# First down projection: a buffer of its own for S3, another order on VectorE, and the residual x added by an accumulating DMA

## The chip, the cores and the metric

One Trainium2 chip, 8 cores. Each core runs the same program on one batch element (4096 tokens of 1024 features) and the cores don't exchange data. The time is that of the slowest core in device microseconds (us). TensorE multiplies matrices (PE in the rows), VectorE (DVE) and ScalarE (ACT) work on elements, GpSimd (POOL) does elementwise work too and issues DMAs through a software queue, and SyncE (SP) only issues DMAs, in program order: a wait before one of them holds back all that stand behind it.

## The reference

Two layers. Each normalizes x, runs a recurrence s over it, computes a feed-forward part g and adds s * silu(g) to x. The stretch of interest is the second half of layer 0:

```python
xn = _layernorm(x, axis=-1)
s = _L0_attn_ref(xn, ...)                  # a linear recurrence over the tokens
h = gelu(xn @ ternary(W1).T + b1)          # [4096, 4096]
g = silu(h @ ternary(W2).T + b2)           # the first down projection
x = x + s * g                              # written to x1, read by layer 1
```

Layer 1 does the same with another recurrence, whose projections begin with a layer norm of x1.

## The kernel before

The program runs in five stages on every engine (a to e), each a list of instructions written out by hand in a fixed order and tied to the other engines by semaphores. Stage b is the down projection and the tail of the first recurrence; the change is in it.

Stage b works on 16 pairs of token tiles (a tile is 128 tokens). For a pair p, h is 2 tiles by 2 halves of 2048 features, loaded from HBM into four buffers: bq[0], bq[1] (first tile, first and second half), bq[2] and bq3 (second tile; bq3 alternates between bq[3] and bq4). The output of a pair is four quarters of 128 x 512, called m = 4p to 4p+3, and Q stands for 4p in the code. Pair 0 is computed directly, 32 matmuls a quarter (`pe_b_first`). The others use a scheme of seven products of 16 matmuls in place of eight (`pe_b_pair`), each into one of the banks X, Y, Z: X with bq[0]; Z with S1 and T1; X again with S2 and T2; Y with bq[1]; X with S3 and T3; Z with S4; X with bq3 and T4. Here S1 = bq[2] + bq3, S2 = S1 - bq[0], S3 = bq[0] - bq[2] (which overwrites bq[2]) and S4 = bq[1] - S2 are made by VectorE for each pair (`dve_b_hs`, parts 1 to 4), and T1 to T4 are sums of blocks of W2, made once; T3 overwrites a block of W2a after pair 0 (`dve_b_t3`, four quarters).

Between the products ScalarE copies X and Z out into gs[q] (`act_b_copy`), VectorE adds the next product to it (`dve_b_add`), ScalarE applies silu. TensorE also transposes the recurrence's output sv for a quarter m into a bank (`pe_b_trans`), and VectorE multiplies gs by it (`dve_b_gs`): this is s * g. Then comes the residual (`pool_b_x`): GpSimd adds gs to a slot of x,

```python
e.tensor_add(xr[m % 3][:], xr[m % 3][:], gs[out_q(m)][:]).then_inc(pool_x, 1)
```

and at once issues the write of that slot to x1. SP loads x for quarter m into slot m % 3 after the write of m - 3 has landed (`sp_b_x`, semaphore d_xo).

The recurrence's tail runs beside it, for 8 heads per block of 4 tiles: SP loads gva and sv (`sp_b_gv`, `sp_b_sv`, 1 MB each), VectorE scans gva into rda (`dve_b_1`), GpSimd takes differences of rda (`pool_b_rd`), ScalarE takes exponentials and a logarithm (`act_b_a`, `act_b_2`), VectorE scales sv by gva (`dve_b_m`, "m" below) and scans it (`dve_b_3`). In the last pairs the next stage's first layer norms (`dve_c_ln`, loads of xc, and `pool_c_r` for the reciprocal roots on GpSimd) are woven in by `dve_b_c`, `sp_b_c` and `pool_b_c`.

The order of each engine within a pair stands in `dve_b`, `pool_b`, `sp_b`, `pe_b_pair` and `act_b`.

Of the kernel before, what the change touches and what calls it, by code (L numbers as in the profile page):

```python
# [38 lines left out]
def build():  # L39
# [788 lines left out]

    def sp_b_x(e, m):
        if m < 3:  # L830
            e.wait_ge(dve_w2, 96)
        else:
            e.wait_ge(d_xo[m % 3], 16 * (m // 3))
        n, hf = out_tile(m)
        e.dma_start(out=xr[m % 3][:], in_=x[n * 128:(n + 1) * 128, hf * 512:(hf + 1) * 512]).then_inc(d_xr[m % 3], 16)
# [1434 lines left out]
```

## Time and profile before

| | us |
|---|---|
| median of 3 runs | 2870.37 |
| lowest and highest run | 2867.63, 3237.57 |
| profiled execution | 2873.37 |
| its span on the slowest core (7), and on the fastest (3) | 2871.8, 2856.3 |
| busy in the span: PE, DVE, ACT, POOL | 2713.8 (94%), 1755.1 (61%), 1215.3 (42%), 498.9 (17%) |
| stage b's down projection on core 7 | from 614.70 to 1096.43 |

The profiled execution is one run under the hardware profiler; its rows give times from the start of the span of core 7. A row of the timeline names start, length, engine, line of the code, operation and tiles, and in brackets how long the engine was idle before it and what ended that. An engine that isn't the bottleneck may be idle at no cost. The fp8 operands of T and W2a are printed as fp8e4, the activations as bf16.

### The profile page before, as it was taken

The page shows a single profiled execution, that of the slowest core. Times are in us where ns is not written, and L with a number is a line of the kernel's source. Part 1 is how long each engine was busy: PE and PEld are TensorE (multiplying, and loading weights), DVE is VectorE, ACT ScalarE, POOL GpSimd, SP SyncE. Part 2 cuts the span into 40 slices and gives each one's busy share as a digit, 9 for nine tenths or more (in the row PEclk, how much of TensorE's full clock was granted, in tenths as well). Part 3 has the DMA queues.
Part 4 walks back from the last instruction along what each step waited for, and adds up shares of the span by engine and source line. Part 5 has one row for each costly group of instructions (what it writes and reads, how often), then busy time and mean ns, then how long its engine had stood idle before and what let it go on. Part 6 is the DMA issues. An engine that isn't in the chain of part 4 may idle for free.

```text
span 2871.8 us, 40479 instructions; the slowest of 8 cores (2856.3 to 2871.8 us)
## 1 busy us (share of the span) xinstructions
PE 2713.8 (94%) x13654; PEld 1277.7 (44%) x13654; DVE 1755.1 (61%) x2783; ACT 1215.3 (42%) x1904; POOL 498.9 (17%) x477
## 2 busy tenths in 40 slices
PE   2589999999999988998999999999999999999998
PEld 1244444444444444444444444444444444444444
DVE  4844567588879863444443466666666637666666
ACT  4555555685657634334334333333433311221221
POOL 1001111135555542111110000000000012121111
PEclk9999999999999999999999999999999999999999
DMA  9378888557888767554433466644566564554543
GB/s 287 116 219 270 266 270 262 187 169 217 243 230 245 216 168 185 142 139 128 140 127 115 123 169 187 179 146 158 168 181 180 172 140 134 161 164 143 171 149 121
DMA packets 271033, 515.89 MB, mean 180 GB/s; under 512 B 24561, under 2 KB 149745, under 8 KB 267634
## 3 DMA queue, kind: packets, MB, share of 16 engines
q1 hardware_dynamic: 239442, 426.50, 47.2%
q0 software_dynamic: 31392, 86.80, 13.3%
q8 instruction: 117, 1.92, 0.3%
q14 instruction: 82, 0.67, 0.1%
HBM read 360.27 MB, written 185.20 MB: 190 GB/s over the span
## 4 chain that ended last, share of the span: by engine, by line
PE 74%; DMA 8%; DVE 7%; issue 4%; ACT 2%; SPq 2%; POOL 2%; DVEq 0%; POOLq 0%; ACTq 0%
PE ps L1711 12%; PE ps L1716 11%; PE ps L577 11%; PE ps L1958 9%; PE ps L1385 6%; PE ps L1994 6%; PE ps L1413 6%; PE ps L968 3%; DMA x<-xr 2%; DMA bq<-h 2%; SPq L461 2%; PE ps L1673 1%; POOL rda L875 1%; DMA xs<-xst 1%; PE ps L1677 1%
## 5 line engine op out<-in xcount | busy, mean ns | idle before, releaser
L577 PE MATMUL ps<-xnT,W1t 128*128 128x512 bf16 x2048 | 465.4, 383 | 16.5 <-DVE W1t L628 10.3
L577 PEld LDWEIGHTS ps<-xnT,W1t 128*128 128x128 fp8e4 x2048 | 201.7, 99 | 253.2 <-issue 30.1
L1799 DVE TENSOR_TENSOR hgs<-sg,ps 128x512 bf16<-128x512 bf16 x192 | 131.9, 688 | 293.0 <-PE ps L1716 187.8
L1857 ACT ACTIVATE sg<-ps 128x512 bf16<-128x512 f32 x192 | 111.7, 597 | 426.0 <-PE ps L1711 425.6
L769 ACT ACTIVATE hst<-ps,b1s 128x512 bf16<-128x512 f32 x256 | 173.0, 688 | 189.2 <-PE ps L577 189.1
L1385 PE MATMUL ps<-uT,wz 128*128 128x512 bf16 x1024 | 228.5, 382 | 0.0
L1413 PE MATMUL ps<-wx,uT 128*128 128x512 bf16 x1024 | 226.8, 381 | 0.0
L968 PE MATMUL ps<-W2a,bq 128*128 128x512 fp8e4 x960 | 217.0, 379 | 0.0
L1711 PE MATMUL ps<-xg,wga 128*128 128x512 bf16 x768 | 181.8, 379 | 3.7 <-ACT sg L1857 2.8
L1517 DVE TENSOR_TENSOR xst<-ps,bx 128x512 bf16<-128x512 f32 x128 | 86.8, 689 | 156.9 <-PE ps L1413 78.7
L1711 PE MATMUL ps<-xg,wgb 128*128 128x512 bf16 x768 | 181.7, 379 | 0.0
L1716 PE MATMUL ps<-xg,wua 128*128 128x512 bf16 x768 | 181.4, 379 | 0.0
L1716 PE MATMUL ps<-xg,wub 128*128 128x512 bf16 x768 | 181.4, 379 | 0.0
L1958 PE MATMUL ps<-wda,hq 128*128 128x512 bf16 x720 | 160.3, 379 | 0.0
L1925 POOL TENSOR_TENSOR xv<-xv,bo 128x1024 f32<-128x1024 f32 x32 | 84.4, 2648 | 411.2 <-ACT xv L2154 411.0
L1413 PEld LDWEIGHTS ps<-wx,uT 128*128 128x128 bf16 x1024 | 100.0, 98 | 118.6 <-issue 2.6
L1385 PEld LDWEIGHTS ps<-uT,wz 128*128 128x128 bf16 x1024 | 99.7, 99 | 117.7 <-issue 3.1
L875 POOL TENSOR_TENSOR rda<-rda 128x512 f32<-128x512 f32 x64 | 118.6, 1872 | 172.9 <-DVE rda L1083 101.4
L1532 ACT ACTIVATE uT<-ps,bet,gam 128x128 bf16<-128x128 bf16 x256 | 92.6, 471 | 128.2 <-PE ps L1356 128.2
L2162 ACT ACTIVATE gx<-ps 128x512 f32<-128x512 f32 x45 | 26.9, 597 | 272.4 <-PE ps L1958 272.4
L968 PEld LDWEIGHTS ps<-W2a,bq 128*128 128x128 bf16 x960 | 93.8, 98 | 106.1
L1562 ACT ACTIVATE zst<-ps,bz 128x512 bf16<-128x512 f32 x128 | 87.0, 693 | 109.6 <-PE ps L1385 108.6
(265 smaller groups left out, 4396.1 us busy)
## 6 DMA issues: line engine op xcount, KB each, us to landing
h<-hst SPq DMA_DIRECT2D x128, 256.0 KB, 3.9
wst<-W2T POOLq DMA_DIRECT2D x64, 512.0 KB, 6.9
bq<-h SPq DMA_DIRECT2D x64, 512.0 KB, 8.2
gt<-thx SPq DMA_DIRECT2D x56, 512.0 KB, 4.1
hg<-hgs SPq DMA_DIRECT2D x48, 512.0 KB, 3.6
hq<-hg SPq DMA_DIRECT2D x64, 384.0 KB, 3.2
xt<-x SPq DMA_DIRECT2D x32, 512.0 KB, 7.3
wbp<-W1T SPq DMA_DIRECT2D x16, 1024.0 KB, 28.2
```

The costliest lines, as they stand in the source:

```text
L577: i = e.matmul(psum[fbank(n)][:], W1t[dc][:, ft * 128:(ft + 1) * 128], xnT[b % 2][:, dc, :], start=(dc == 0), stop=(dc == 7))
L769: e.activation(hst[p % 4][:, :, ft % 2, :], psum[fbank(n)].rearrange("p (c t) -> p c t", t=128), AF.Gelu, bias=b1s[:, ft:ft + 1])._wait_ge ...
L875: e.tensor_sub(R[:, 0:512], R[:, 1:513], R[:, 0:512]).then_inc(pool_rd, 1)
L968: t = e.matmul(P[:], A[:, f, :], B[:, f, :], start=(first and f == 0), stop=(stop and f == 15), skip_group_check=not first)
L1385: i = e.matmul(P[:], wz[dc][:, s * 128:(s + 1) * 128], U[:, dc, :], start=(dc == 0), stop=(dc == 7))
L1413: i = e.matmul(P[:], U[:, dc, tt * 128:(tt + 1) * 128], wx[dc][:, fb * 512:(fb + 1) * 512], start=(dc == 0), stop=(dc == 7))
L1711: t = e.matmul(psum[i % 2][:], wg[dc][:, ft * 128:(ft + 1) * 128], X[:, dc, :], start=(dc == 0), stop=(dc == 7))
L1716: t = e.matmul(psum[2 + i % 2][:], wu[dc][:, ft * 128:(ft + 1) * 128], X[:, dc, :], start=(dc == 0), stop=(dc == 7))
L1799: e.tensor_mul(hgs[j][:, :, ft % 4, :], sg[i % 2].rearrange("p (c t) -> p c t", t=128), psum[2 + i % 2].rearrange("p (c t) -> p c t", t=12 ...
L1857: e.activation(sg[i % 2][:], psum[i % 2][:], AF.Silu, scale=1.0 / 127.0)._wait_ge(pe_g, i + 1).then_inc(act_g, 1)
L1958: t = e.matmul(P[:], A[:, f, :], B(f), start=(first and f == 0), stop=(f == 11), skip_group_check=not first)
L1994: t = e.matmul(P[:], A[:, f, :], B(f), start=(first and f == 0), stop=(f == 7), skip_group_check=not first)
```

## The change

What it does, by engine:

- **Buffers.** S3 gets a buffer bS3 of its own (pairs 1 to 14), so that bq[2] may be loaded again once S3 is formed. The last quarter of x (m = 63) gets a slot of its own, xr3, loaded early.
- **Residual.** GpSimd no longer adds. It issues a DMA that adds gs to the slot xr[m % 3] (`accum_op=ALU.add`), and only after issuing the one for quarter m it waits for the one of m - 1 to land and issues the write of m - 1 to x1 (`pool_b_out`). ScalarE may overwrite gs[q] once the accumulation has landed (`x_added`); SP may load a slot again once the write has landed (`x_gone`).
- **T3.** Two of its four quarters are made by GpSimd (`pool_b_t3`), two by VectorE in pair 1.
- **VectorE.** One function for pairs 1 to 13 (`dve_b_pair`) and one for the last two (`dve_b_last`), in which the layer norms of the next stage are cut in three parts.
- **SP.** bq[0] and bq[2] are loaded together after a pair's first product; the loads of xc for the next stage come at other places. The load of bq[2] for pair 1 waits for the first 16 matmuls that read it (pe_half).
- One load of weights, wz[7], and the order of GpSimd's other DMAs move in pairs 14 and 15.

The diff, cut to its core (declarations and semaphore names left out):

```diff
@@ sp_b_h, sp_b_x
-                e.wait_ge(pe_dn, nd(p - 1, 4 if p == 1 else 5))
+                if p == 1:
+                    e.wait_ge(pe_half, HALFB + 1)
+                else:
+                    e.wait_ge(dve_bh, 4 * (p - 2) + 3)
...
+    def xrm(m):
+        return xrb[3 if m == 63 else m % 3]
+    def x_there(m):
+        return (d_xr3, 80) if m == 63 else (d_xr[m % 3], 16 * (m // 3 + 1))
+    def x_gone(m):
+        return d_xo[m % 3], 32 * (m // 3 + 1)
+    def x_added(m):
+        return d_xo[m % 3], 32 * (m // 3) + 16
...
-            e.wait_ge(d_xo[m % 3], 16 * (m // 3))
+            e.wait_ge(*x_gone(m - 3))
...
-        if Q == 58:
-            e.wait_ge(dve_r3, 64)
+        if Q == 56:
+            e.wait_ge(dve_rm, 64)
             sp_c_load(e, 0)
             sp_c_load(e, 1)
-        if Q in (59, 60, 61, 62):
-            sp_c_load(e, Q - 57)
+        if Q in (57, 59, 61, 62):
+            sp_c_load(e, {57: 2, 59: 3, 61: 4, 62: 5}[Q])
@@ pool_b_x, pool_b
-        e.wait_ge(d_xr[m % 3], 16 * (m // 3 + 1))
+        e.wait_ge(*x_there(m))
         e.wait_ge(dve_gs, m + 1)
-        e.tensor_add(xr[m % 3][:], xr[m % 3][:], gs[out_q(m)][:]).then_inc(pool_x, 1)
+        if m == 63:
+            e.wait_ge(*x_gone(60))
+        e.dma_start(out=xrm(m)[:], in_=gs[out_q(m)][:], accum_op=ALU.add).then_inc(x_added(m)[0], 16)
+        if m:
+            pool_b_out(e, m - 1)
+
+    def pool_b_out(e, m):
         n, hf = out_tile(m)
-        e.wait_ge(pool_x, m + 1)
-        e.dma_start(out=x1_d[...], in_=xr[m % 3][:]).then_inc(d_xo[m % 3], 16)
+        e.wait_ge(*x_added(m))
+        e.dma_start(out=x1_d[...], in_=xrm(m)[:]).then_inc(x_gone(m)[0], 16)
...
+    def pool_b_t3(e, i):
+        sl = slice(4 * i, 4 * i + 4)
+        e.wait_ge(pe_dn, 3)
+        e.tensor_sub(W2a[:, sl, 512:1024], W2a[:, 16:32, 512:1024][:, sl, :], W2a[:, sl, 512:1024], saturate=False).then_inc(pool_t3, 1)
@@ dve_b_hs
-            e.tensor_sub(bq[2][:], bq[0][:], bq[2][:])._wait_ge(dve_bh, c + 1).then_inc(dve_bh, 1)
+            if 2 <= p < 15:
+                e.wait_ge(pe_dn, nd(p - 1, 5))
+            S3 = bS3 if p < 15 else bq[2]
+            e.tensor_sub(S3[:], bq[0][:], bq[2][:])._wait_ge(dve_bh, c + 1).then_inc(dve_bh, 1)
@@ act_b_free
-            e.wait_ge(pool_x, out_m(p - 1, q) + 1)
+            e.wait_ge(*x_added(out_m(p - 1, q)))
@@ new
+    def dve_b_last(e):
+        dve_b_hs(e, 14, (3,))
+        dve_b_3(e, 55)
+        dve_b_gs(e, 55)
+        dve_b_3(e, 56)
+        dve_b_add(e, 14, 0)
+        dve_b_hs(e, 14, (4,))
+        dve_b_3(e, 57)
+        dve_b_gs(e, 56)
+        dve_c_ln(e, 0, (1,))
+        dve_b_add(e, 14, 1)
+        dve_b_gs(e, 57)
+        dve_c_ln(e, 0, (2,))
+        dve_b_add(e, 14, 2)
...
```

**VectorE, from the last add of pair 2 to S3 of pair 3.** The names: L1118 adds a product to gs, L1112 multiplies gs by the recurrence, L1064, L1069 and L1071 form S1, S2 and S3, L1094 is m, L1083 and L1086 belong to the scan into rda, L1102 to that of sv. Before:

```order
L1118 TENSOR_TENSOR gs_146<-gs_146,ps 128x512
L1112 TENSOR_TENSOR gs_145<-gs_145,ps 128x512
L1112 TENSOR_TENSOR gs_148<-gs_148,ps 128x512
L1064 TENSOR_TENSOR bS_159<-bq_155,bq_157 128x2048
L1094 SCALAR_TENSOR_TENSOR sv_149<-gva,sv_149 128x512 x4
L1112 TENSOR_TENSOR gs_146<-gs_146,ps 128x512
L1069 TENSOR_TENSOR bS_160<-bS_159,bq_153 128x2048
L1112 TENSOR_TENSOR gs_147<-gs_147,ps 128x512
L1071 TENSOR_TENSOR bq_155<-bq_153,bq_155 128x2048
```

In the new kernel the lines are L1177 (add), L1171 (multiply), L1120, L1125, L1130 (S1, S2, S3), L1153 (m), L1161 (scan of sv):

```order
L1177 TENSOR_TENSOR gs_146<-gs_146,ps 128x512
L1153 SCALAR_TENSOR_TENSOR sv_149<-gva,sv_149 128x512 x4
L1171 TENSOR_TENSOR gs_145<-gs_145,ps 128x512
L1171 TENSOR_TENSOR gs_148<-gs_148,ps 128x512
L1120 TENSOR_TENSOR bS_161<-bq_156,bq_158 128x2048
L1171 TENSOR_TENSOR gs_146<-gs_146,ps 128x512
L1125 TENSOR_TENSOR bS_162<-bS_161,bq_154 128x2048
L1130 TENSOR_TENSOR bS_159<-bq_154,bq_156 128x2048
L1161 SCALAR_TENSOR_TENSOR sv_149<-rda,sv_150,sv_149 128x512
L1171 TENSOR_TENSOR gs_147<-gs_147,ps 128x512
L1161 SCALAR_TENSOR_TENSOR sv_149<-rda,sv_150,sv_149 128x512
```

m has moved ahead of the two multiplications and of S1, S3 goes to bS3 (the name bS_159), and the fourth quarter's multiplication stands behind the next scan of sv in place of before S3.

**GpSimd, one pair (from the differences of rda to the weights wz).** L880 is the addition, L883 the write of x1. Before:

```order
L875 TENSOR_TENSOR rda<-rda 128x512 x2
L880 TENSOR_TENSOR xr_142<-xr_142,gs_145 128x512
L883 DMA x<-xr_142 128x512
L880 TENSOR_TENSOR xr_143<-xr_143,gs_148 128x512
L883 DMA x<-xr_143 128x512
L880 TENSOR_TENSOR xr_144<-xr_144,gs_146 128x512
L883 DMA x<-xr_144 128x512
L875 TENSOR_TENSOR rda<-rda 128x512 x2
L880 TENSOR_TENSOR xr_142<-xr_142,gs_147 128x512
L883 DMA x<-xr_142 128x512
L887 DMA wz_166<-Win 128x2048
L888 DMA wz_166<-Win 128x136
```

In the new kernel L908 is the difference, L915 the accumulating DMA, L922 the write of the quarter before:

```order
L908 TENSOR_TENSOR rda<-rda 128x512 x2
L915 DMA xr_144<-gs_145 128x512
L922 DMA x<-xr_143 128x512
L915 DMA xr_142<-gs_148 128x512
L922 DMA x<-xr_144 128x512
L915 DMA xr_143<-gs_146 128x512
L922 DMA x<-xr_142 128x512
L908 TENSOR_TENSOR rda<-rda 128x512 x2
L915 DMA xr_144<-gs_147 128x512
L922 DMA x<-xr_143 128x512
L926 DMA wz_166<-Win 128x2048
L927 DMA wz_166<-Win 128x136
```

Every addition has become a DMA, and a write now names the slot of the quarter before: it stands behind the next quarter's accumulation.

**SP, one pair.** L835 (now L865) loads x, L782 (now L790) gva, L788 (now L796) sv, L827 (now L838) a buffer of h. Before:

```order
L827 DMA bq_157<-h 128x2048
L835 DMA xr_143<-x 128x512
L788 DMA sv_150<-gt 128x4x512
L827 DMA bq_153<-h 128x2048
L835 DMA xr_144<-x 128x512
L835 DMA xr_142<-x 128x512
L827 DMA bq_155<-h 128x2048
L827 DMA bq_154<-h 128x2048
L835 DMA xr_143<-x 128x512
```

Changed:

```order
L838 DMA bq_158<-h 128x2048
L865 DMA xr_143<-x 128x512
L796 DMA sv_150<-gt 128x4x512
L838 DMA bq_154<-h 128x2048
L838 DMA bq_156<-h 128x2048
L865 DMA xr_144<-x 128x512
L865 DMA xr_142<-x 128x512
L838 DMA bq_155<-h 128x2048
L865 DMA xr_143<-x 128x512
```

The load of bq[2] (bq_155, now bq_156) stands right behind that of bq[0] (bq_153, now bq_154) and ahead of two loads of x.


## Rows read from the trace of the kernel before

**Rows 1.** Busy times of stretches, core 7: stretch, length, busy (count), granted clock, DMA share.

```profile
645.89:680.97 35.08, 29.90 (x132) 13.53 (x130) 31.06 (x28) 18.22 (x29) 15.06 (x13) 0.90 0.76 218
680.97:1021.51 340.54, 326.78 (x1562) 154.40 (x1561) 288.69 (x321) 223.86 (x348) 197.20 (x157) 0.99 0.81 230
1021.51:1062.87 41.36, 30.85 (x148) 14.59 (x146) 26.37 (x37) 7.32 (x12) 14.63 (x16) 0.88 0.55 150
1062.87:1096.43 33.56, 30.37 (x185) 15.87 (x182) 18.73 (x38) 15.27 (x39) 14.38 (x19) 1.00 0.85 181
```

**Rows 2.** Timeline of TensorE: start, length, line, tiles, [idle before, releaser].

```profile
655.60 6.54 PE L968 MATMUL ps<-T,bS 128*128 128x512 fp8e4 x16 [5.18 <-DVE bS L1064]
...
700.66 0.63 PE L940 MATMUL ps<-idf,sv 128*128 128x128 f32 x4 [0.49 <-DVE sv L1102]
...
708.46 3.62 PE L968 MATMUL ps<-W2a,bq 128*128 128x512 fp8e4 x16
...
735.27 3.62 PE L968 MATMUL ps<-W2a,bq 128*128 128x512 fp8e4 x16
...
742.57 5.30 PE L968 MATMUL ps<-T,bS 128*128 128x512 fp8e4 x16 [2.78 <-DVE bS L1064]
```

**Rows 3.** Waits of TensorE from 600 to 1120: total, times, longest.

```profile
PE ps L940 <- DVE gs L1112: 11.5, 2, 10.0
PE ps L968 <- DVE bS L1064: 10.9, 4, 5.2
PE ps L940 <- DVE sv L1102: 8.3, 7, 2.3
PE ps L1356 <- DVE ub L1445: 7.5, 1, 7.5
```

**Rows 4.** Timeline of VectorE in pairs 1 to 3 and at the stage's end.

```profile
643.44 10.17 DVE L1051 TENSOR_TENSOR W2a<-W2a 128x2048 fp8e4<-128x2048 fp8e4 x4
...
691.56 3.91 DVE L1102 TENSOR_TENSOR_SCAN sv<-rda,sv,sv 128x512 f32<-128x512 f32 x2
...
698.05 2.46 DVE L1102 TENSOR_TENSOR_SCAN sv<-rda,sv,sv 128x512 f32<-128x512 f32 x2
...
705.38 1.28 DVE L1112 TENSOR_TENSOR gs<-gs,ps 128x512 f32<-128x512 f32 x2
710.89 1.22 DVE L1064 TENSOR_TENSOR bS<-bq,bq 128x2048 bf16<-128x2048 bf16 x1 [4.24 <-DMA bq<-h]
712.04 2.49 DVE L1094 SCALAR_TENSOR_TENSOR sv<-gva,sv 128x512 f32<-128x512 f32 x4
...
1048.71 1.29 DVE L1429 BATCH_NORM_STATS2 sst<-xc 128x6 f32<-128x512 f32 x2 [7.09 <-DMA xc<-x]
...
1115.94 0.16 DVE L1434 TENSOR_TENSOR ssm<-smv,r_all 128x1 f32<-128x1 f32 x1 [13.06 <-POOL r_all L1336]
```

**Rows 5.** Waits of SP from 600 to 1120.

```profile
SPq L833 <- DMA x<-xr: 320.4, 51, 25.7
```

**Rows 6.** Timeline of SP in pair 3: issue of a load of sv.

```profile
716.64 0.66 SPq L788 DMA_DIRECT2D sv<-gt  x1
```

**Rows 7.** DMA view from 645 to 1046: count, KB each, median us to landing.

```profile
xr<-x SPq DMA_DIRECT2D x56, 256.0 KB, 5.2
...
gva<-gt SPq DMA_DIRECT2D x12, 1024.0 KB, 7.3
...
xc<-x SPq DMA_DIRECT2D x2, 512.0 KB, 7.7
```

**Rows 8.** The writes of x1 (L883) from 645 to 1046.

```profile
DMA to landing us min/median/max: 2.4/5.2/10.1
```

**Rows 9.** DMA view at 688.3: one write of x1 beside the big loads.

```profile
x<-xr POOLq DMA_DIRECT2D x1, 256.0 KB, 8.0
```

**Rows 10.** The loads of sv (L788) from 645 to 1046.

```profile
DMA to landing us min/median/max: 10.6/12.5/14.2
```

**Rows 11.** GpSimd's additions (L880) from 645 to 1046: ns min/median/max.

```profile
L880 POOL TENSOR_TENSOR xr<-xr,gs x54: 1253/1998/2191, 654.4 to 1030.8; 128x512 f32<-128x512 f32 x54
```

More of the change, by code:

```diff
@@ L284, in build @@
     XCB = 80
+    T3B = 8
+    HALFB = 2
     def pc(i):
@@ L922, in pool_b @@
                 pool_b_x(e, 4 * p + i)
-            pool_b_c(e, 4 * p + 3)
+                if p == 14 and i == 0:
+                    pool_c_r(e, 0)
+        pool_c_r(e, 1)
+        pool_b_x(e, 59)
+        e.wait_ge(pe_dn, nd(14, 5))
+        pool_b_wz(e, 7)
+        e.wait_ge(pe_dn, nd(15, 2))
+        pool_b_wx(e, (4, 5, 2))
+        pool_c_r(e, 2)
+        e.wait_ge(pe_dn, nd(15, 3))
+        pool_b_wx(e, (6, 7))
+        e.wait_ge(dve_bh, 4 * 14 + 4)
+        pool_b_wx(e, (3,))
+        pool_b_x(e, 60)
+        pool_c_r(e, 3)
+        pool_b_x(e, 61)
+        pool_b_x(e, 62)
         e.wait_ge(pe_dn, nd(15, 7))
@@ L1001, in pe_b_pair @@
             pe_c_trans(e, 2)
-        e.wait_ge(dve_t, 16)
+        e.wait_ge(dve_t, 14)
+        e.wait_ge(pool_t3, T3B + 2)
         e.wait_ge(dve_bh, 4 * (p - 1) + 3)
         e.wait_ge(act_cp, c + 3)
-        product(X, bq[2], W2a[:, 0:16, 512:1024], None, False, True)
+        product(X, bS3 if p < 15 else bq[2], W2a[:, 0:16, 512:1024], None, False, True)
         pe_b_trans(e, 4 * p + 1)
@@ L1138, in dve_b_first, with dve_b_pair @@
         dve_b_m(e, 3)
-        for i in range(4):
-            dve_b_t3(e, i)
+        dve_b_hs(e, 1, (1,))
         dve_b_gs(e, 2)
-        dve_b_hs(e, 1, (1, 2))
+        dve_b_hs(e, 1, (2,))
+    def dve_b_pair(e, p):
+        Q = 4 * p
+        dve_b_hs(e, p, (3,))
+        if p == 1:
+            dve_b_1(e, Q)
+            dve_b_t3(e, 0)
+            dve_b_t3(e, 1)
+        dve_b_3(e, Q - 1)
+        dve_b_gs(e, Q - 1)
+        dve_b_3(e, Q)
+        if p > 1:
+            dve_b_1(e, Q)
+        dve_b_add(e, p, 0)
+        dve_b_hs(e, p, (4,))
+        dve_b_3(e, Q + 1)
+        dve_b_add(e, p, 1)
+        dve_b_1(e, Q + 3)
+        dve_b_add(e, p, 2)
+        dve_b_m(e, Q + 3)
+        dve_b_gs(e, Q)
+        dve_b_gs(e, Q + 1)
+        dve_b_hs(e, p + 1, (1,))
+        dve_b_gs(e, Q + 2)
+        dve_b_hs(e, p + 1, (2,))
@@ new lines, in dve_b_last @@
+    def dve_b_last(e):
[12 more added lines that the diff above has]
+        dve_b_add(e, 14, 2)
+        dve_c_ln(e, 0, (3,))
+        dve_b_hs(e, 15, (1,))
+        dve_b_gs(e, 58)
+        dve_b_hs(e, 15, (2, 3))
+        dve_c_xt(e, 0)
+        dve_c_ln(e, 1, (1,))
+        dve_b_gs(e, 59)
+        dve_c_ln(e, 1, (2, 3))
+        dve_c_ln(e, 2, (1,))
+        dve_c_xt(e, 1)
+        dve_b_add(e, 15, 0)
+        dve_b_hs(e, 15, (4,))
+        dve_c_ln(e, 2, (2, 3))
+        dve_b_gs(e, 60)
+        dve_b_add(e, 15, 1)
+        dve_c_ln(e, 3, (1,))
+        dve_b_gs(e, 61)
+        dve_c_xt(e, 2)
+        dve_c_ln(e, 3, (2,))
+        dve_b_add(e, 15, 2)
+        dve_c_ln(e, 3, (3,))
+        dve_b_gs(e, 62)
+        dve_c_xt(e, 3)
+        dve_b_gs(e, 63)
@@ L1169, in dve_b @@
-        dve_b_gs(e, 63)
+        for p in range(1, 14):
+            dve_b_pair(e, p)
+        dve_b_last(e)
     def act_b_eps(e, Q):
```

106 lines of the change are left out of this document (43 added, 63 removed).

## The prediction

> **What bounds the kernel now.** I start from the busy times of the page, which the table above gives: TensorE works for 94% of the span, so the time is its work and its waits, and I look only for the waits. The busy times of stretches say where they are [rows 1]. The change touches the stretch from 645.89, where the first pair of the down projection begins, to 1118.77, where the next stage runs freely. A pair of token tiles without a stall takes 26.81 us (708.46 to 735.27, the starts of pairs 3 and 4) [rows 2]. Against that, pair 1 takes 35.08 (8.3 too many), pairs 2 to 13 take 340.54 (18.8 too many for twelve), pair 14 takes 41.36 (14.6) and pair 15 takes 33.56 (6.8, some of it transposes of the next stage). Behind pair 15 stands a wait of 7.5 [rows 3] and a slow stretch after it, some 9 in all.
>
> The waits by cause [rows 3] are all for VectorE: its products gs 11.5, its sums bS 10.9, its scans sv 8.3, its layer norm ub 7.5. The rest is the clock: the 16 matmuls after a wait of 5.18 take 6.54 us and those after one of 2.78 take 5.30, where 3.62 is usual [rows 2]; pair 1 has a granted clock of 0.90 [rows 1]. So what the change can win is these 57 us, 2.0% of 2870, less a wait of 0.49 that stays in every second pair, since the scan behind Y is longer than the product beside it [rows 2].
>
> Then I follow VectorE back through a pair [rows 4]: it multiplies two quarters at 705.38 and then waits 4.24 us for bq before it can form S1. That load is late because bq[2] comes free only with the fifth product, and because SP, in order, has stood at loads of x that wait for a write of x1: 320.4 us of SP's time [rows 5]. After such a wait VectorE brings S1 late and TensorE waits for it, 2.78 at 742.57 [rows 2].
>
> **The change part by part.** I count from a pair's start, its first product into X. TensorE's own work stays.
>
> Own buffer bS3. S3 no longer overwrites bq[2], whose load can follow that of bq[0] soon after the pair's start, some 20 us before VectorE wants it. The waits for bS in pairs 2 to 13 (2.78, 2.3 and smaller, all but the 5.2 of pair 1 in [rows 3]) go, with their slow clock. The scalings m now stand ahead of two multiplications, 2.49 us for the four [rows 4]: gs of a pair's first quarter comes that much later. TensorE doesn't read it, but the x ring does (below).
>
> T3 leaves the head of VectorE's list: 10.17 us at 643.44 [rows 4], behind which TensorE waits 5.18 and runs slow for 2.9 more [rows 2], 8.1 in all. What is late next: GpSimd makes half of T3 between x(1) and x(2). The trace has no such subtraction; by elements, an addition of 512 takes it 1.25 to 2.19 us [rows 11], so one of 2048 takes 5 to 9. I take 5, the low end, as these are bytes in place of floats, hence two from about 645 to 655. Only then is x(2) accumulated, landing 3 to 5 us later, near 660; then ScalarE copies, and its work up to the next copy, which X's third product awaits, is another 4 to 5 us: 665 against the 661.7 at which TensorE arrives. With 3 to 4 us of that and some stretching of VectorE beside GpSimd I keep **3 us of gain** in pair 1, between 0 and 8. The stretching: beside GpSimd's work two scans of VectorE take 3.91 us, without it 2.46 [rows 4], so 1.4 us for the addition's and subtractions' 4 or so. By that ratio T3 costs VectorE 3.7 us, about the slack that it has there. The Trainium skill ("SBUF — State Buffer", Who interferes with whom) says that a VectorE instruction with two SBUF inputs and a GpSimd instruction that reads SBUF block each other fully. By that rule T3 would cost VectorE up to its whole 10 us and pair 1 would gain nothing; the scans' rows speak for less.
>
> GpSimd's additions go, 54 of a median of 2.0 us [rows 11]. They are not on the path; they are worth perhaps 1 us per pair to VectorE, which then has more slack.
>
> **The x ring is the price.** The trace shows no accumulating DMA, so its landing A is bounded by the nearest rows, GpSimd's writes of 256 KB: 2.4 to 10.1, median 5.2 [rows 8], 8.0 beside the big loads [rows 9]. It stands for an addition that was done in 1.3 to 2.2. Besides, the write of quarter m is issued only after the accumulation of m+1, so a slot of xr comes free late, and two circles form. Call the end of gs(Q), the product of a pair's first quarter, 0.
>
> Circle 1, through TensorE: GpSimd issues the accumulation (0.15), the write of Q-1 at 0.7, landed after W; SP loads Q+2 (0.1), landed after L; accumulation of Q+2 (0.1), landed after A; ScalarE's copy 0.7, then X's third product. From that product's start to gs(Q) it is 8.8 us in the trace (the transposes behind it start at 700.66 after a wait of 0.49, so it began at 696.55; gs begins at 705.38) [rows 2, 4], plus 2.5 for m and 0.65 for itself: 11.95. With W 2.9 (near the low end of the writes, as nothing big flies then) and L 4.8 (under the median of 5.2 [rows 7]) the circle is 21.3 + A. Up to A = 5.5 it costs nothing, with 8.0 it costs 2.5 per pair, with 10.1 it costs 4.6.
>
> Circle 2, through SP: Q+2 is accumulated at 8.7; the write of Q+1 goes at 9.3 and lands after W'; only then does SP, in order, load x of the next pair's first quarter and then sv (0.1 and 0.45), landing after S; then m 2.5 and gs 0.65. The sum is 13.1 + W' + S. Now sv is issued 8.2 us into the pair (716.64) [rows 6] and used some 25 us after that; in the new kernel it is issued near 17 and used at 25. S is 12.5 in the median [rows 10], with gva and two bq beside it; gva itself, of the same 1 MB, takes 7.3 [rows 7]. In the new order sv flies without gva, so I take the middle, 9.9; W' 6.0, a little over the median. The circle is 29.0, against 26.81: **2.2 us per pair**. Its ends are 13.1 + 2.4 + 7.3 = 22.8 (nothing lost) and 13.1 + 10.1 + 14.2 = 37.4 (10.6 per pair).
>
> The Trainium skill ("Collectives: The Full Stack", The bandwidth ceiling) says that an add in the DMA engines needs two source reads, which halves its rate. If a write's shortest landing, 2.4, were moving data in half of its time, A would rise by 1.2, an estimate; circle 1 would stay the lesser one and the sum the same. No row here shows such a DMA.
>
> So in pairs 2 to 13 18.8 go and 12 x 2.2 = 26.4 come: **a loss of 7.6**.
>
> The end. In pair 14 TensorE waits 10.0 for gs [rows 3], because VectorE stands 7.09 us before the load of xc with its adds behind it [rows 4]. The new order multiplies quarter 56 first. What is late next: the loads of xc come after x(56), which waits for the write of quarter 53, near 17.8 in the pair; with 7.7 us of landing [rows 7] they are there past 25, VectorE asks at 20, and the add behind the norm's first part, which X4 awaits at 23.4, comes near 28: over 4 us, some 6 with the slow clock. In pair 15 the third tile's norm, cut into pieces between the adds, is 2 to 3 us later for TensorE than now. Of 21.4 of excess some 16 stay: **5 us of gain**. Behind pair 15 the norm of tile 4 waits for GpSimd until 1115.94, 13.06 us [rows 4], since GpSimd stands at x(63), whose load SP issues after the write of quarter 60. With its own buffer xr3 the load is out of that line; the accumulation still waits for that write, and GpSimd then for its landing: **4 us of gain** of some 9.
>
> The sum against the profiled execution, 2873.4 us (2871.8 and 1.6 around it): 3 - 7.6 + 5 + 4 = 4.4 less, 2869. That execution lies 3.0 above the median of the runs, so I predict **2866** us: no change, as 2%, 57 us, is about what a measurement of this kernel can tell.
>
> **The rivals.**
> The ring is hidden: cut apart, the transfers land in their quiet times (A up to 5.5, W' + S up to 13.7). For it: the shortest landings, and sv that now has 12 us to spare; against it: the DMA engines are already busy for 0.81 of pairs 2 to 13 [rows 1] and 14 MB are added there. Then only 0.5 in every second pair stays, 3 of 18.8: 15.8 + 12 = 28 less, 2843; with more at the end 2830.
>
> The ring binds hard (slower, the other side): the place is the load of sv behind the write of the quarter before; the price is 12 times what circle 2 exceeds 26.81 by. It decides once W' + S passes 16.3, where 12 x 2.57 eats all gains (18.8 + 12). With W' 8.0 and S 12.5, both rows of busy moments, the circle is 33.6, or 6.8 per pair: 82 - 31 = 51 slower, 2921; waits over 2.3 add slow clock, 1.7 each [rows 2]. Past 88 us of new waits it is over 2% slower.
>
> Nothing moves: VectorE and TensorE wait as long in other places, 2870. This lies inside the forecast's range and only the trace tells it apart.
>
> **How the numbers follow.** Forecast (1 to 3.5 us per pair, 2851 to 2882) 0.40, nothing moves 0.04, hidden (2830 to 2851) 0.26, slower within 2% (2882 to 2927) 0.19, slower by more 0.08; over 2% faster 0.03, since every wait would have to go. Within 2% is then 0.89. For 8 in 10 I leave out the two outer cases and the far part of the slower one: 2828 to 2915.
>
> **What would show it.** No wait for bS at S1T1, in pair 1 or later, and VectorE no longer waiting for bq. If circle 2 holds, VectorE waits for the load of sv before m in most pairs; if circle 1, TensorE waits at X's third product for ScalarE's copy, and ScalarE for GpSimd's queue. The pair's length in the middle of the stage tells all: 26.8 hidden, 29 forecast, 33 the slow rival. I am wrong if A lies far outside 2.4 to 10, if SP no longer waits for writes, or if pair 14 waits longer than now.

## The result, and the profile after

The changed kernel takes 2974.07 us in the median of 5 runs (lowest 2949.07), against 2870.37 before: **ratio 1.027, 95% interval 1.0246 to 1.0297**, by which it is some 78 us slower. Disturbed runs, of which there were several, are left out of all ratios; where too few others were left for an interval, the lowest run is given; the rows of experiment 9 are from a core of the undisturbed half of the chip.

The profiled execution has a span of 2947.5 us on its slowest core (2), 75.7 more than before. First the stretches of [rows 1], now pair 1, pairs 2 to 13, pair 14 and pair 15, with the same columns: length, busy time (count) of PE, PEld, DVE, ACT and POOL, granted clock, DMA share, GB/s.

```profile
642.13:675.48 33.35, 29.18 (x132) 13.35 (x130) 31.58 (x26) 18.21 (x29) 18.81 (x10) 0.90 0.59 185
675.48:1091.91 416.43, 353.28 (x1562) 159.87 (x1561) 262.10 (x324) 224.70 (x348) 134.63 (x156) 0.92 0.79 219
1091.91:1128.07 36.16, 30.75 (x147) 14.22 (x146) 21.00 (x31) 7.32 (x12) 10.05 (x14) 0.91 0.78 191
1128.07:1169.56 41.49, 33.59 (x186) 17.28 (x183) 19.77 (x43) 15.41 (x39) 14.50 (x21) 0.92 1.00 208
```

Pairs 2 to 13 take 416.43 where they took 340.54: the whole loss, 75.9, is there. It has two parts. The same 1562 matmuls are busy for 353.28 in place of 326.78, 26.5 more, at a clock of 0.92 in place of 0.99; the other 49.4 are waits. (Core 2 is the slowest; in the mean of the eight cores these pairs take 401.8 where they took 340.8.) The waits of TensorE from 600 to 1250 (as [rows 3]):

```profile
PE ps L1023 <- ACT gs L1299: 45.9, 11, 6.0
PE ps L1450 <- DVE ub L1539: 18.5, 5, 10.1
PE ps L1023 <- DMA bq<-h: 18.3, 9, 4.5
PE ps L1023 <- DVE bS L1120: 4.2, 1, 4.2
PE ps L1023 <- DVE gs L1177: 3.9, 1, 3.9
PE ps L993 <- DVE sv L1161: 0.5, 1, 0.5
```

The waits for bS are gone but for one in pair 1, and in their place stand ScalarE's copy into gs (L1299), 45.9 in 11 waits, and the loads of bq, 18.3 in 9. In pairs 2 to 13, in the mean of the cores, TensorE waits 40.6 for the copy and 14.0 for bq; before it waited there for neither. What the copy waits for shows in the timelines of one middle pair, 783.54 to 817.21. TensorE:

```profile
783.54 3.62 PE L1023 MATMUL ps<-W2a,bq 128*128 128x512 fp8e4 x16
...
803.13 6.46 PE L1023 MATMUL ps<-W2a,bS 128*128 128x512 fp8e4 x16 [3.85 <-ACT gs L1299]
...
817.21 3.62 PE L1023 MATMUL ps<-W2a,bq 128*128 128x512 fp8e4 x16
```

ScalarE's copy, and GpSimd's queue (accumulation of Q, write of Q-1, accumulation of Q+2, write of Q+1):

```profile
802.39 0.60 ACT L1299 ACTIVATE gs<-ps 128x512 f32<-128x512 f32 x1 [6.05 <-DMA xr<-gs]
```

```profile
784.78 0.89 POOL L915 DMA_DIRECT2D xr<-gs  x1 [3.52 <-DVE gs L1171]
785.37 0.86 POOL L922 DMA_DIRECT2D x<-xr  x1
...
793.13 0.85 POOL L915 DMA_DIRECT2D xr<-gs  x1 [3.87 <-DMA xr<-x]
793.68 0.85 POOL L922 DMA_DIRECT2D x<-xr  x1
```

SP's queue (x of Q+2, then of Q+3, gva, bq, then x of the next pair's first quarter, and sv):

```profile
788.99 0.33 SPq L865 DMA_DIRECT2D xr<-x  x1
...
792.20 0.33 SPq L865 DMA_DIRECT2D xr<-x  x1
792.72 0.38 SPq L790 DMA_DIRECT2D gva<-gt  x1
793.41 0.33 SPq L838 DMA_DIRECT2D bq<-h  x1
803.00 0.33 SPq L865 DMA_DIRECT2D xr<-x  x1
803.38 0.43 SPq L796 DMA_DIRECT2D sv<-gt  x1
```

VectorE, its m and its multiplications, first of pairs 2 and 3, then of this pair:

```profile
710.05 2.50 DVE L1153 SCALAR_TENSOR_TENSOR sv<-gva,sv 128x512 f32<-128x512 f32 x4 [4.53 <-DMA sv<-gt]
...
745.03 2.50 DVE L1153 SCALAR_TENSOR_TENSOR sv<-gva,sv 128x512 f32<-128x512 f32 x4 [5.14 <-DMA sv<-gt]
...
783.54 1.27 DVE L1171 TENSOR_TENSOR gs<-gs,ps 128x512 f32<-128x512 f32 x2
...
814.54 2.73 DVE L1153 SCALAR_TENSOR_TENSOR sv<-gva,sv 128x512 f32<-128x512 f32 x4 [0.34 <-DMA sv<-gt]
817.20 1.27 DVE L1171 TENSOR_TENSOR gs<-gs,ps 128x512 f32<-128x512 f32 x2
```

Both circles of the prediction can be read off. **Circle 1:** gs(Q) at 783.54; accumulation of Q 784.78; write of Q-1 785.37, landed by 788.99, when SP loads x for Q+2; once that is there, Q+2 is accumulated at 793.13; the DMA view gives this accumulation 9.2 us to landing,

```profile
xr<-gs POOLq DMA_DIRECT2D x1, 256.0 KB, 9.2
```

so the copy comes at 802.39 and X's third product at 803.13, 3.85 late and, after the wait, 2.84 longer than the usual 3.62. **Circle 2:** the write of Q+1 from 793.68 takes as long, so SP stands until 803.00; sv goes at 803.38 and is there at 814.5, where m has been waiting 0.34; gs at 817.20. Both circles are 33.66 long and close within 0.34 of each other. In pairs 2 and 3 circle 2 leads, with 4.53 and 5.14 of waiting for sv; later circle 1 does.

In eleven of the twelve pairs this accumulation of Q+2 takes 8.5 to 10.3 us and the write behind it 8.6 to 10.9. Both are issued within some two microseconds of gva and bq: SP issues gva behind x of Q+3, whose release comes just as x of Q+2 has landed. The accumulation of Q, issued when no such load is, takes 3.3 to 3.6 in every pair. From 645 to 1100 the landings (least, median, longest) of the accumulations are:

```profile
DMA to landing us min/median/max: 3.3/5.4/10.3
```

### The profile page after: what moved, and what is told of

It is laid out like the page before. It is cut to its first block, busy times and chain, and to the rows that moved or that the text cites. A ratio compares the mean times of both kernels' runs of the same rounds, so it can differ in the third digit from the quotient of the medians.

```text
span 2947.5 us, 40510 instructions; the slowest of 8 cores (2915.2 to 2947.5 us)
## 1 busy us (share of the span) xinstructions
PE 2741.0 (93%) x13654; PEld 1284.1 (44%) x13654; DVE 1721.7 (58%) x2781; ACT 1217.0 (41%) x1904; POOL 436.4 (15%) x479
## 3 DMA queue, kind: packets, MB, share of 16 engines
q0 software_dynamic: 40608, 103.58, 16.1%
## 4 chain that ended last, share of the span: by engine, by line
PE 75%; DMA 14%; DVE 4%; issue 2%; SPq 2%; ACT 2%; POOL 1%; DVEq 0%; POOLq 0%; ACTq 0%
PE ps L585 14%; PE ps L1807 11%; PE ps L1812 11%; PE ps L2054 9%; PE ps L1479 6%; PE ps L2090 6%; PE ps L1507 5%; DMA x<-xr 5%; PE ps L1023 3%; DMA xr<-gs 3%; DMA sv<-gt 2%; DMA xr<-x 2%; SPq L469 1%; DMA xs<-xst 1%; PE ps L1769 1%
## 5 line engine op out<-in xcount | busy, mean ns | idle before, releaser
L585 PE MATMUL ps<-xnT,W1t 128*128 128x512 bf16 x2048 | 463.9, 383 | 15.7 <-DVE W1t L636 10.3
L1023 PE MATMUL ps<-W2a,bq 128*128 128x512 fp8e4 x736 | 172.1, 388 | 18.3 <-DMA bq<-h 18.3
L908 POOL TENSOR_TENSOR rda<-rda 128x512 f32<-128x512 f32 x64 | 101.1, 1639 | 186.2 <-DVE rda L1142 114.7
L612 DVE TENSOR_SCALAR thx<-thx,par 128x512 f32<-128x512 f32 x56 | 27.3, 487 | 169.6 <-ACT thx L724 169.6
```

The lines of the kernel that those rows point to most:

```text
L585: i = e.matmul(psum[fbank(n)][:], W1t[dc][:, ft * 128:(ft + 1) * 128], xnT[b % 2][:, dc, :], start=(dc == 0), stop=(dc == 7))
L908: e.tensor_sub(R[:, 0:512], R[:, 1:513], R[:, 0:512]).then_inc(pool_rd, 1)
L1023: t = e.matmul(P[:], A[:, f, :], B[:, f, :], start=(first and f == 0), stop=(stop and f == 15), skip_group_check=not first)
```

## The experiments

Pairs 2 to 13 are the clearest measure, since the ends differ by their own causes. Each length is from one profiled execution; the mean is that of its eight cores (of four in 9), and so are TensorE's waits in these pairs, for ScalarE's copy and for the loads of bq.

| kernel | pairs 2 to 13, us (core) | mean | waits: copy, bq | whole, ratio to before |
|---|---|---|---|---|
| before | 339.9 (2), 340.5 (7) | 340.8 | 0, 0 | 1 |
| changed | 416.4 (2), 392.9 (7) | 401.8 | 40.6, 14.0 | 1.0271 (1.0246 to 1.0297) |
| 1 additions on GpSimd | 339.3 (2), 335.6 (7) | 337.4 | 0.6, 2.4 | 0.9960 (0.9947 to 0.9974) |
| 2 the same, writes late | 362.3 (2), 387.5 (7) | 371.1 | 0.2, 28.4 | 1.0004 (0.9971 to 1.0036) |
| 3 plain copy | 369.8 (2), 380.6 (7) | 372.5 | 16.1, 19.3 | 1.0118 (1.0094 to 1.0143) |
| 4 fourth slot | 357.9 (2), 360.8 (7) | 361.0 | 11.4, 15.3 | 1.0094 (1.0074 to 1.0114) |
| 5 fourth slot, plain copy | 347.5 (2), 344.9 (7) | 343.8 | 1.2, 11.1 | 0.9951 (0.9927 to 0.9975) |
| 6 m later | 380.8 (1) | 376.0 | 7.7, 28.2 | lowest 2906.27 |
| 7 fourth slot, m later | 352.5 (5), 342.3 (7) | 349.7 | 12.5, 5.3 | lowest 2889.11 |
| 8 write at once | 433.2 (7) | 432.2 | 77.8, 0 | 1.0428 (1.0400 to 1.0455) |
| 9 accumulation alone | 447.6 (2) | 447.9 | 0, 17.9 | lowest 3002.01 |
| 10 T3 earlier | 340.9 (6) | 336.3 | 0.7, 2.1 | 0.9957 (0.9940 to 0.9973) |
| 11 bq[2] behind x | 345.5 (1) | 342.8 | 0.5, 0 | 0.9971 (0.9959 to 0.9982) |
| 12 fourth slot, additions | 332.4 (2), 332.3 (3) | 332.3 | 0.3, 0 | lowest 2860.34 |

The ratios of 2, 5 and 7 must be read with care. The kernel before took about 2869 us in the runs beside the others, but 2897.27 (lowest 2881.66) beside these three, which ran on another chip: there, in most of its executions, one to three pairs of neighbouring cores took 2883 us or more, while the other cores stayed at 2854 to 2880. The traces of 2, 5 and 7 show nothing of the kind outside stage b: behind pair 15 their cores take 1761 to 1774 us, where those of experiment 1 take 1763 to 1771. So for these three the ratio flatters the kernel by up to 1%, and I compare times and the pairs' lengths.

**1. Additions on GpSimd.** Everything else of the change stays.

```diff
-        e.dma_start(out=xrm(m)[:], in_=gs[out_q(m)][:], accum_op=ALU.add).then_inc(x_added(m)[0], 16)
-        if m:
-            pool_b_out(e, m - 1)
+        e.tensor_add(xrm(m)[:], xrm(m)[:], gs[out_q(m)][:]).then_inc(pool_x, 1)
+        pool_b_out(e, m)
```

> The changed kernel, but GpSimd adds gs to x again and issues the write of the same quarter at once; buffers, T3, VectorE's and SP's new orders stay. Ring theory (the loss comes from the accumulating DMA's landing and the late write): all of the loss of 78 us goes and most of the old waits too, 2835 to 2855 us, ratio 0.99 to 0.995 to before, pairs of 26.8 to 27.3. Order theory (the new orders and the T3 on GpSimd cost the time): stays above 2900. If both share it: 2870 to 2900.

Measured 0.9960, a little less of a gain than the theory of the ring expected: the accumulating DMA with its late write costs 3.1% of the time, more than the whole loss, and the rest of the change gains 0.4%. No long wait of TensorE for the copy is left in its list:

```profile
PE ps L1448 <- DVE ub L1537: 12.9, 4, 4.2
PE ps L991 <- DVE sv L1159: 7.9, 7, 1.4
PE ps L1021 <- DVE bS L1118: 6.1, 2, 5.0
```

The 6.1 is mostly pair 1's. Its rows on VectorE, GpSimd and TensorE:

```profile
642.60 8.76 DVE L1118 TENSOR_TENSOR bS<-bq,bq 128x2048 bf16<-128x2048 bf16 x1 [2.42 <-DMA bq<-h]
642.65 7.61 POOL L936 TENSOR_TENSOR W2a<-W2a 128x2048 fp8e4<-128x2048 fp8e4 x2
651.60 1.01 PE L1021 MATMUL ps<-T,bS 128*128 128x512 fp8e4 x2 [5.03 <-DVE bS L1118]
```

S1, 1.22 us elsewhere, takes 8.76, just the 7.61 of GpSimd's two subtractions and its own time.

**2. Additions, but each write behind the next quarter's addition.** The diff of 1 with `if m: pool_b_out(e, m - 1)` kept.

> The changed kernel with GpSimd's additions in place of the accumulating DMA, and each write of x1 still issued only behind the next quarter's addition. It keeps the late write and takes only the DMA out. Theory: the circle with A near 2 in place of 9 is about 24 us and hidden under a pair's 26.8, so 2855 to 2865, like the kernel with additions and the write at once (2857). Rival (the late write, not the DMA, is what the x ring pays for): 2900 or more, with waits of TensorE for ScalarE's copy.

The ratio, 1.0004, is only 0.44 points over experiment 1, but it is one of the flattering ones. The time is 2888 to 2906 us, against 2856 to 2860 in experiment 1: the rival's price, not the theory's. In pairs 2 to 13 every core takes 357.2 or more, where in experiment 1 none takes over 341.8; in the mean 34 us more, half of the 64 between experiment 1 and the changed kernel. The rival's sign, waits for ScalarE's copy, isn't there, though: circle 1 is hidden. What TensorE waits for is bq, and VectorE for sv. Core 7:

```profile
PE ps L1023 <- DMA bq<-h: 41.9, 11, 8.0
```

```profile
813.42 2.50 DVE L1153 SCALAR_TENSOR_TENSOR sv<-gva,sv 128x512 f32<-128x512 f32 x4 [5.23 <-DMA sv<-gt]
```

```profile
816.91 5.57 PE L1023 MATMUL ps<-W2a,bq 128*128 128x512 fp8e4 x16 [5.55 <-DMA bq<-h]
```

SP, held by the write until 793.28, then issued x, gva, bq, x, sv at 795.50 and bq at 796.53 in a row, and the last two took 17.8 and 20.1 us. So the late write alone, with no DMA in place of the addition, holds up sv and bq; my expectation had looked at circle 1 only.

**3. A plain copy in place of the accumulation.** It leaves the residual x out of x1.

```diff
-        e.dma_start(out=xrm(m)[:], in_=gs[out_q(m)][:], accum_op=ALU.add)...
+        e.dma_start(out=xrm(m)[:], in_=gs[out_q(m)][:])...
```

> The changed kernel with plain copies of gs into the slots of x in place of accumulations, so the residual x is left out of the first layer's result; every wait and order is the same. If the addition inside the DMA (a second read) is what makes the third accumulation take 9 us, its landing falls to 5 or 6 and the time to 2890 to 2910. If it is the company of the gva and bq loads, the landing stays at 8 to 9 and the time at 2935 to 2950.

1.0118: 1.5 points, 44 us, are the add within the DMA (29 in pairs 2 to 13, in the mean); 1.6 points over experiment 1 come with a DMA of any kind and its late write. Pairs 2 to 13 are as long as in experiment 2, 372.5 and 371.1, so there these 1.6 points are mostly the late write. From 645 to 1100 the copies land in

```profile
DMA to landing us min/median/max: 2.3/3.6/8.6
```

so the add costs 1.0 at least and 1.8 in the median. The copy of Q+2, beside gva, still takes 7.1 to 8.6 in ten of the twelve pairs of core 7, where I expected 5 or 6: most of its length is the company of the loads.

**4. A fourth slot of x.** SP loads x after the write of m - 4. The slot lies where one block of wz goes, whose load moves behind the write of quarter 59.

```diff
-        return xrb[3 if m == 63 else m % 3]
+        return xrb[3 if m == 63 else (0, 1, 2, 4)[m % 4]]
...
-            e.wait_ge(*x_gone(m - 3))
+            e.wait_ge(*x_gone(m - 4))
```

> The changed kernel with four slots for x in place of three (the fourth lies where weights wz[6] go, which are loaded at the stage's end instead). The load for the third quarter then no longer waits for the write that is issued behind the first accumulation. Circle theory (late write, load, accumulation in a row): the third accumulation goes out 4 to 6 us behind gs of the first quarter, before the gva load, and lands in 4 to 6 us; ScalarE's copy no longer holds TensorE; pairs of 27.5 to 30, 2865 to 2895 us. Load theory (the accumulations simply take too much of the DMA engines): pairs stay above 32 and the time above 2925.

Both circles begin with the release of a slot, and with four slots they loosen: 1.8 points, 51 us, though 2896 is 1 us outside what I expected. TensorE's waits on core 7, the slowest, and the wait for the copy on core 2:

```profile
PE ps L1453 <- DVE ub L1542: 27.4, 6, 14.5
PE ps L1026 <- DMA bq<-h: 23.5, 9, 5.1
PE ps L1026 <- ACT gs L1302: 6.1, 7, 2.0
```

```profile
PE ps L1026 <- ACT gs L1302: 20.8, 11, 3.5
```

What is left is waits for bq, a longer end (ub), and on four of the eight cores 17 to 22 us of waits for the copy: there the circle through TensorE is shorter, but not open.

**5. A fourth slot and the plain copy** (residual left out).

> The changed kernel with a fourth slot of x and with plain copies of gs into the slot, so that the residual x isn't added in stage b. Theory: the DMA's add costs twice, once in the circle and once as load on the DMA engines that makes bq and the others land later; with four slots the circle is open, so what the plain copy still wins is the load alone: 2870 to 2890 against 2896 with the adding DMA. If the add cost nothing but its place in the circle, the time stays at 2896 within 5; if all that remained were the add, it is 2857 as with GpSimd's additions.

The ratio is 0.9951, against the slow cores of its chip; the time is 2877 to 2884 us, as the theory expected, 16 under experiment 4 and 23 over experiment 1. In pairs 2 to 13 the plain copy takes 17 us less than the add. But the theory's cause isn't borne out: 10 of the 17 are waits for ScalarE's copy, which the shorter landing ends, and only 4 are waits for bq, which on cores 0, 2, 5 and 6 even grow (on core 2 from 6.2 to 14.2). So with four slots the add costs mostly by its place ahead of the copy, and what its load on the DMA engines costs isn't shown. That the load is there, the queues show. Share of the 16 DMA engines from 680 to 1050 (queue, packets, MB, share), adding kernel of experiment 4, then this one, then of experiment 1 GpSimd's queue alone:

```profile
q1 hardware_dynamic: 26127, 62.20, 56.6%
q0 software_dynamic: 12922, 29.57, 35.2%
```

```profile
q1 hardware_dynamic: 27409, 66.10, 62.9%
q0 software_dynamic: 10199, 31.13, 24.9%
```

```profile
q0 software_dynamic: 6369, 18.19, 16.0%
```

54 copies bring GpSimd's queue from 16.0 to 24.9% of 370 us, some 0.61 us of all engines each; 51 accumulations bring it to 35.2%, some 1.39 each, 2.3 times as much. With the add the two queues hold the engines for 92% of the time, with the copy for 88% and more is moved. The Trainium skill ("Collectives: The Full Stack", The bandwidth ceiling) says of collectives that an add in the DMA engines needs two source reads, which halves the rate; this trace agrees, with its 2.3.

**6. m behind S1 as before, in pairs 1 to 13.**

```diff
         dve_b_add(e, p, 2)
-        dve_b_m(e, Q + 3)
         dve_b_gs(e, Q)
         dve_b_gs(e, Q + 1)
         dve_b_hs(e, p + 1, (1,))
+        dve_b_m(e, Q + 3)
```

> The changed kernel with VectorE's scalings m back behind S1, as before, for pairs 1 to 13. In the circle through TensorE gs of the first quarter then comes 2.5 us earlier: pairs shorter by 2.5 and with the slow clock of fewer waits up to 4, 30 to 31 us; 12 pairs make 30 to 45 us, 2905 to 2920. If the circle through SP and the load of sv binds instead, m stands in it too and is only moved behind gs, so the gain is similar but VectorE would wait for sv; if neither circle binds, nothing changes: 2945 to 2955.

As expected; its lowest run is 43 us under the changed kernel's. gs no longer stands behind m's wait for sv (circle 2 no longer closes) and circle 1 is 2.5 shorter: the waits for the copy fall from 45.9 on core 2 to 6.4 on core 1, the slowest here (in the mean from 40.6 to 7.7). The loads of bq are now waited for, 28.2 in the mean in place of 14.0:

```profile
PE ps L1023 <- DMA bq<-h: 30.6, 9, 6.1
...
PE ps L1023 <- ACT gs L1299: 6.4, 4, 2.4
```

**7. The fourth slot and the later m together.**

> The changed kernel with a fourth slot of x and with m behind S1 as before (pairs 1 to 13). Alone the fourth slot took away some 51 us and the later m some 43 of the 78 that were lost. Theory (one circle, gs(Q) to gs(Q) over write, load, accumulation and copy): both remedies loosen the same circle, which the fourth slot has opened already, so the second adds little: 2880 to 2900, waits for ScalarE's copy under 6 us in all, and the rest of the loss stays as waits for the loads of bq. Rival (two separate losses): they add up and the kernel is back at 2850 to 2870.

The lowest run is 7 us under that of experiment 4, and within my theory's range; by the ratio to before, 0.997 against 1.009, the rival would have done better, but that is the chip with the slow cores. In pairs 2 to 13 the later m wins 11 us here, where alone it won 26, so the two remedies overlap by more than half. Two things that I expected are wrong: the waits for the copy are 12.5 in the mean, not under 6, and those for bq fall to 5.3, so bq isn't what is left. No interval can be given.

**8. Accumulate, wait for it, write at once.**

```diff
-        if m:
-            pool_b_out(e, m - 1)
+        pool_b_out(e, m)
```

> The changed kernel, but GpSimd waits for the accumulation of quarter m and issues its write at once, in place of after the accumulation of m+1. If the late write is what makes the circle through TensorE long, the slot for the third quarter is loaded a pair's half earlier and the third accumulation goes out some 8 to 9 us behind gs, or earlier and into a quieter time: pairs of 28 to 30, 2870 to 2900 us. If only the landing of the accumulations beside big loads matters, the pair stays at 33 to 34 and the time at 2940 to 2960.

Wrong side: 1.6 points slower still. GpSimd stands behind each accumulation before it can issue the next, so they come one after another, and TensorE waits for the last of them:

```profile
PE ps L1021 <- ACT gs L1297: 90.8, 21, 10.3
```

The late write is the better of the two ways to use this DMA.

**9. The kernel before with the accumulating DMA alone** (write late up to quarter 55). Neither buffers nor orders are changed.

```diff
-        e.tensor_add(xr[m % 3][:], xr[m % 3][:], gs[out_q(m)][:]).then_inc(pool_x, 1)
-        e.wait_ge(pool_x, m + 1)
-        e.dma_start(out=x1_d[...], in_=xr[m % 3][:])...
+        e.dma_start(out=xr[m % 3][:], in_=gs[out_q(m)][:], accum_op=ALU.add)...
+        if 0 < m <= 55:
+            pool_b_out(e, m - 1)
+        if m >= 55:
+            pool_b_out(e, m)
```

> The kernel before with one part of the change: the residual by the accumulating DMA with the late write of the quarter before (from quarter 55 on the write follows at once, else the last pairs would wait for each other). Buffers and orders are those of before, m stands behind the multiplications. Ring theory: the circle through TensorE is 2.5 us shorter than in the changed kernel, about as in e4, pairs of 29 to 32: 2890 to 2925 us. If the loss needs the new orders too (DMA loads moved together), it stays within 15 us of before: 2860 to 2885.

Its lowest run is 53 us over the changed kernel's, far past either expectation. Core 2, waits of TensorE, and VectorE's S1 in one pair:

```profile
PE ps L980 <- DVE bS L1076: 80.9, 14, 7.7
```

```profile
799.92 1.23 DVE L1076 TENSOR_TENSOR bS<-bq,bq 128x2048 bf16<-128x2048 bf16 x1 [13.93 <-DMA bq<-h]
```

In the old order SP's load of bq[2] stands behind two loads of x, so the ring delays S1 too, by 13.93 in this pair. The new buffers and orders soften what the accumulation does.

**10 and 11. Two small ones on experiment 1.** In 10 GpSimd makes its half of T3 ahead of the additions of quarters 0 and 1; in 11 SP also loads bq[2] behind two loads of x, as before.

```diff
+        pool_b_t3(e, 2)
+        pool_b_t3(e, 3)
         pool_b_x(e, 0)
         pool_b_x(e, 1)
-        pool_b_t3(e, 2)
-        pool_b_t3(e, 3)
```

```diff
-            sp_b_h(e, p + 1, (0, 2) if p else (0, 1, 2))
+            sp_b_h(e, p + 1, (0,) if p else (0, 1, 2))
...
                 sp_b_x(e, 4 * p + 2)
+                sp_b_h(e, p + 1, (2,))
```

> GpSimd adds again, as in e1, and makes its two quarters of T3 before it adds quarters 0 and 1, in place of after them. In e1 the sum S1 of pair 1 took 8.8 us on VectorE, exactly as long as GpSimd's T3 (7.6 us) lay beside it. If the two block each other wholly, S1 is over some 5 us earlier here, and the wait of 5.0 and its slow clock in pair 1 go: 6 us faster than e1, about 2851, ratio 0.993 to before. If S1 was slow for another reason (its buffers, the load), it stays at 8 us and the time at 2857.

> As e6, with the load of bq[2] behind the two loads of x on SP, no longer beside that of bq[0]. The waits of TensorE at the start of a pair for bq[0] (2.2 and 1.4 us in e1, with slow clock) go if the two loads hold each other up: 3 to 5 us faster than e6. If bq[2] then comes late for S1, VectorE waits for it and the gain is lost: same as e6 or up to 10 slower.

In 10 the block moves from S1 to m, which takes 10.75 us beside GpSimd's 8.50 in place of 2.50; pair 1 is 32.3 in place of 34.7, but the whole is the same within its interval, 0.9957, without the further gain that I expected. In 11 waits for bS come back, 11.5 in 8, and the ratio is 0.9971: no gain, and not the 3 to 5 us that I had thought possible.

**12. The fourth slot with GpSimd's additions,** a control for the end of 4, 5 and 7.

> The changed kernel with four slots of x and GpSimd's additions in place of the accumulating DMA, the write at once. A control for the four-slot kernels: the fourth slot lies where one block of wz goes, whose load on GpSimd then stands behind the write of quarter 59, and their pair 15 is 54 to 60 us long against 42 to 45 with three slots. Theory (that length is the price of the moved load, not of the adding DMA): pairs 2 to 13 take 335 to 345 as with three slots and additions (339), pair 15 again 54 to 60, and the whole is 2860 to 2870 against 2857. Rival (the long pair 15 comes from the DMA's add or copy): pair 15 takes 42 to 45 and the time stays at 2857 or falls.

Pairs 2 to 13 are better than expected, 332.2 to 332.4 on all eight cores and without a wait for bq, but pair 15 takes 43.7 to 49.0 on cores 2, 3 and 7, nearer to the rival. So the long pair 15 of the four-slot kernels with a DMA isn't the moved load alone: there GpSimd stands at that load for a write (18.0 in experiment 4), which here is long done. The lowest run, 2860.34, is no better than experiment 1, whose kernel (2857) stays with 10 the fastest complete one.

## Why the prediction was wrong

The forecast was 2866 with 0.08 for over 2% slower; the time is 78 over before.

- **The step that failed is the size of two landings, W' and A.** I took W' (the write of Q+1) as 6.0 and let A (the accumulation of Q+2) be covered up to 5.5. In eleven of twelve pairs they take 8.6 to 10.9 and 8.5 to 10.3. I had the nearest row, 8.0 beside the big loads [rows 9], and treated it as an end, when the ring's own order makes it the usual case. With W' 9.2 and S 11.1 my sum for circle 2, 13.1 + W' + S, gives 33.4 against 33.66 measured; my 29.0 gave 2.2 per pair, and 7.9 was measured on core 2, 94.7 over twelve pairs (6.7 in the mean of the cores).
- **A path was left out: bq behind the held SP.** I followed SP's wait for the late write only to x and sv. The bq of the next pair stand behind them in the same queue, and go out in one burst when the write has landed. TensorE waits 14.0 for them in pairs 2 to 13, in the mean. Experiment 2 shows what the late write costs without any accumulation: 34 of the 64 us between experiment 1 and the changed kernel.
- **Circle 1 was called the lesser.** From pair 4 on it leads. 21.3 + 9.2 is 30.5, and the slow clock behind the wait belongs in the circle: 2.8 more makes 33.3. I had priced the clock outside the circles; in pairs 2 to 13 it is 26.5 of the 75.9.
- **The rival "binds hard" is what happened,** at its place and with its price per pair (33.6), and its 2921 fell short in two ways: pairs 2 to 13 were 94.7 over twelve pairs of 26.81, not 82, by the clock and longer landings, and the 12 us of gains that it took off for the other pairs and the end didn't come.
- **Waits for bS** went in pairs 2 to 13 as forecast, and VectorE waits for bq there only once, 0.6. Experiment 1 shows what that is worth with the additions kept: 340.8 becomes 337.4 in the mean, not the 18.8 that I had put against the ring. TensorE's waits for sv stay, 7.9 in place of 8.6, where I had left 3; and 2.4 of waits for bq are new.
- **Pair 1:** 35.08 became 33.35, 1.7 in place of 3. I had foreseen no wait for bS; there is one of 4.2, since S1 takes 6.81 beside GpSimd's T3 of 7.62. The Trainium skill ("SBUF — State Buffer", Who interferes with whom) says that a VectorE instruction with two SBUF inputs and a GpSimd instruction that reads SBUF contend for a port pair that is locked for one of them; I let the scans' rows [rows 4] speak for less. The trace agrees with the rule: S1 ends 1.1 after GpSimd, its own length. T3's cost on GpSimd, 3.8 a quarter, was under my 5.

```profile
641.85 7.62 POOL L937 TENSOR_TENSOR W2a<-W2a 128x2048 fp8e4<-128x2048 fp8e4 x2
643.75 6.81 DVE L1120 TENSOR_TENSOR bS<-bq,bq 128x2048 bf16<-128x2048 bf16 x1 [5.06 <-DMA bq<-h]
```

- **The end.** In pair 14 the wait at its last product is 3.88 and the product 2.5 longer, against over 4 and some 6 forecast: right, and for the reason given, a wait of 5.44 for xc ahead of the add. Pair 15, though, is 41.49, 7.9 longer than before, so that it eats the 5.2 of pair 14 and both together lose 2.7 where I had a gain of 5. Behind it the norm of tile 4 still waits for GpSimd, 12.71 against 13.06 [rows 4], and TensorE 10.10 against 7.5: the 4 us of gain didn't come.

```profile
1121.19 6.15 PE L1023 MATMUL ps<-T,bq 128*128 128x512 fp8e4 x16 [3.88 <-DVE gs L1177]
...
1194.51 1.01 PE L1450 MATMUL ps<-idb,ub 128*128 128x128 bf16 x8 [10.10 <-DVE ub L1539]
```

```profile
1191.68 0.16 DVE L1528 TENSOR_TENSOR ssm<-smv,r_all 128x1 f32<-128x1 f32 x1 [12.71 <-POOL r_all L1430]
```

- **Not settled:** how much of the add's price, 29 us in pairs 2 to 13 with three slots and 17 with four, is longer circles and how much is load; and what of experiment 1's 12 us comes from which edit. By the matmuls of stage c most of it lies behind the down projection: there, from pair 15's end to the last product with wz, core 2 takes 481.8 where before it took 485.9.

## What to carry to other kernels

A transfer put in place of an elementwise operation must be timed at the moment at which the queues will issue it: write out each ring of release, load, use and write, and all that stands behind its waits in the same queue; look which big loads the same release sets free, and take the landing from such a burst, not from the median. Put the slow clock that follows a wait inside the ring, as it lengthens each turn. Change one thing at a time: that a write is issued later cost as much here as the DMA itself. And before a DMA replaces an engine's work, look which of the two is nearer its limit: GpSimd was busy for 17% of the time and the DMA engines for 81% of this stage.

## What the runs showed of the hardware

- An accumulating DMA of 256 KB between two SBUF tiles lands in 3.3 / 5.4 / 10.3 us (least, median, longest, from 645 to 1100), a plain copy of the same in 2.3 / 3.6 / 8.6; in time of the DMA engines it is some 1.39 against 0.61.
- A bf16 addition of two SBUF tiles on VectorE makes next to no progress while GpSimd subtracts in SBUF: 8.76 and 6.81 us in place of 1.22; four scalings of sv by gva took 10.75 in place of 2.50.
- On one chip the kernel before took 2897 where it took 2869 on others, by single pairs of neighbouring cores that were some 30 us longer; what slows them is not known.
